# Second attention of a two-layer decoder: row sums of queries by keys from products with ones

### What does this kernel compute?

```python
s = jnp.einsum('bihd,bjhd->bhij', k, k) * scale
s = jnp.where(strict, s, -jnp.inf)
...
L = p * beta.transpose(0, 2, 1)[..., None]
A = L + jnp.eye(T, dtype=L.dtype)[None, None]
u = jax.scipy.linalg.solve_triangular(A, v.transpose(0, 2, 1, 3), lower=True)
sc = jnp.einsum('bihd,bjhd->bhij', q, k) * scale
causal = idx[:, None] >= idx[None, :]
sc = jnp.where(causal, sc, -jnp.inf)
attn = jax.nn.softmax(sc, axis=-1)
o = jnp.einsum('bhij,bhjd->bihd', attn, u).reshape(B, T, HID)
return o @ Wo
```

### Which lines change?

The exponentials of queries by keys no longer write row sums. For every head, `attend` makes, ahead of the two products with the solution into bank 7, two products of the same shape into bank 6, with a constant in place of the solution: 16 columns of ones and 16 of zeros, in the order that the head's parity asks for. Every row of the head's 16 in bank 6 then holds its row sums, already turned and spread. The inversion, spreading, turning and copy of the row sums go; VectorE takes the reciprocal of bank 6 just ahead of weighing the outputs. The next batch's solve waits for that reciprocal instead of ScalarE's copy.

```diff
-        o_product, o_ready, den_ready, den_turned, den_out, wo_product, added = (
-            sem("o_product"), sem("o_ready"), sem("den_ready"), sem("den_turned"), sem("den_out"), sem("wo_product"),
-            sem("added"))
-        diag_out, scaled, u_zeroed = sem("diag_out"), sem("scaled"), sem("u_zeroed")
+        o_product, o_ready, den_ready, wo_product, added = (
+            sem("o_product"), sem("o_ready"), sem("den_ready"), sem("wo_product"), sem("added"))
+        diag_out, scaled, u_zeroed, ones_set = sem("diag_out"), sem("scaled"), sem("u_zeroed"), sem("ones_set")
...
-        den = tmp("den", [P, 2, 2, HN, TPB], F32)
+        den = tmp("den", [P, 2, HN, TPB], F32)
+        one_of_two = tmp("one_of_two", [P, 4 * HD], F32)
...
-        INVERT_DEN, TURN_DEN, OUT_DEN, WEIGH_O, PROJECT, ADD = 35, 36, 37, 40, 41, 41
+        WEIGH_O, PROJECT, ADD = 40, 41, 41
...
                 pool.memset(u[:], 0.0).then_inc(u_zeroed, 1)
+                pool.memset(one_of_two[:], 0.0).then_inc(ones_set, 1)
+                pool.wait_ge(ones_set, 1)
+                pool.memset(one_of_two[:, 0:HD], 1.0).then_inc(ones_set, 1)
+                pool.memset(one_of_two[:, 3 * HD:4 * HD], 1.0).then_inc(ones_set, 1)
+                pool.wait_ge(ones_set, 3)
...
-                            pe.wait_ge(den_out, b)
+                            pe.wait_ge(den_ready, b)
...
                 def attend(b, heads):
                     if heads[0] == 0:
+                        pe.wait_ge(ones_set, 3)
                         pe.wait_ge(u_out, 16 * (b + 1))
...
                         at = S * (h // 8)
-                        pe.matmul(k.ps[rows, 7, at:at + S], u_padded(0, h), a[:, h, 0:S], start=h < 8 and h % 2 == 0,
-                                  stop=False, skip_group_check=True)
-                        last = pe.matmul(k.ps[rows, 7, at + P:at + S], u_padded(1, h), a[:, h, S:S + P], start=False,
-                                         stop=True, skip_group_check=True)
+                        ones = one_of_two[:, 2 * HD * (h % 2):2 * HD * (h % 2 + 1)]
+                        for bank, left in ((6, (ones, ones)), (7, (u_padded(0, h), u_padded(1, h)))):
+                            pe.matmul(k.ps[rows, bank, at:at + S], left[0], a[:, h, 0:S], start=h < 8 and h % 2 == 0,
+                                      stop=False, skip_group_check=True)
+                            last = pe.matmul(k.ps[rows, bank, at + P:at + S], left[1], a[:, h, S:S + P], start=False,
+                                             stop=True, skip_group_check=True)
                     if heads[-1] == HN - 1:
                         last.then_inc(o_product, 1)
-
-                def turn_den(b):
-                    pe.wait_ge(den_ready, b + 1)
-                    for c in range(KC):
-                        for t in range(TPB):
-                            last = pe.transpose(k.ps[:, 6, (c * TPB + t) * P:(c * TPB + t + 1) * P],
-                                                ot[:, c, t * P:(t + 1) * P], k.ident[:])
-                    last.then_inc(den_turned, 1)
...
                         for t, cols in ((0, slice(0, P)), (1, slice(P, E1COLS))):
+                            sums = {"accum_out": den[:, b % 2, head + i, t:t + 1]} if kind == KK else {}
                             last = act.activation(e[:, at % 2, i, cols], bank[:, cols], ACT.Exp,
-                                                  bias=nmax[:, kind, head + i, t:t + 1],
-                                                  accum_out=den[:, kind, b % 2, head + i, t:t + 1])
+                                                  bias=nmax[:, kind, head + i, t:t + 1], **sums)
...
                 for step in range(LAST):
-                    done = due(step, OUT_DEN)
-                    if done >= 0:
-                        act.wait_ge(den_turned, done + 1)
-                        act.activation(ot[:].rearrange("p c s -> p (c s)"), k.ps[:, 6, :], ACT.Copy).then_inc(den_out, 1)
...
-                def invert_den(b):
-
-                    link(dve.reciprocal(rden[:], den[:, QK, b % 2, :, :]))
+                def weigh_o(b):
+
+                    dve.wait_ge(o_product, b + 1)
                     if b >= 1:
                         dve.wait_ge(wo_product, b)
-                    for t in range(TPB):
-                        last = dve.tensor_copy(
-                            ot[:, :, t * P:(t + 1) * P].rearrange("p c (h d) -> p c h d", h=8),
-                            rden[:, :, t:t + 1].rearrange("p (c h) o -> p c h o", c=KC).broadcast_to([P, KC, 8, HD]))
-                    last.then_inc(den_ready, 1)
-
-                def weigh_o(b):
-
-                    dve.wait_ge(den_out, b + 1)
-                    dve.wait_ge(o_product, b + 1)
                     flat = ot[:].rearrange("p c s -> p (c s)")
+                    dve.reciprocal(flat, k.ps[:, 6, :]).then_inc(den_ready, 1)
+                    dve.wait_ge(den_ready, b + 1)
                     dve.tensor_tensor(flat, k.ps[:, 7, :], flat, ALU.mult).then_inc(o_ready, 1)
```

More of the change, by code:

```diff
@@ L1578, in _ @@
                         attend(b, heads)
-                    if due(step, TURN_DEN) >= 0:
-                        turn_den(due(step, TURN_DEN))
                     if due(step, TURN_S) >= 0:
@@ L1645, in factors @@
                     dve.wait_ge(exped, PAIRS1 * b + HN // 2)
-                    link(dve.reciprocal(rden[:], den[:, KK, b % 2, :, :]))
+                    link(dve.reciprocal(rden[:], den[:, b % 2, :, :]))
                     s = srow[:, b, :, :]
@@ L1764, in _ @@
                         invert(b, steps)
-                    if due(step, INVERT_DEN) >= 0:
-                        invert_den(due(step, INVERT_DEN))
                     if due(step, WEIGH_O) >= 0:
```

### What does the profiler show before the change?

How to read it: one execution, slowest core, us unless ns; L and a number is a source line. 1 busy time by engine, 2 the same in 40 slices (tenths; PEclk the granted TensorE clock), 3 DMA queues, 4 the chain that set the end, 5 groups by cost and what they waited for, 6 DMA issues and landing times. The chain is left out here.

```text
span 1075.5 us, 20423 instructions
## 1 busy us (share of the span) xinstructions
PE 837.8 (78%) x6998; PEld 584.6 (54%) x7011; DVE 631.4 (59%) x1605; ACT 414.9 (39%) x1146; POOL 324.3 (30%) x539
## 2 busy tenths in 40 slices
PE   7899513999999999919676598897763614999997
PEld 4799413566666666617454475565542404555554
DVE  3478497355344444235348356476684395788887
ACT  2443121333333333313688355465500043454444
POOL 0200101345544444324458243342000000344442
PEclk9999765999999999958899658588666755999999
DMA  4000271367554632234946450301202031243441
GB/s 148 6 2 1 72 233 47 93 150 190 115 150 103 149 51 46 35 91 63 165 86 70 79 91 11 71 3 36 46 2 40 2 107 59 74 126 123 131 121 49
DMA packets 99498, 87.05 MB, mean 81 GB/s; under 512 B 54198, under 2 KB 88118, under 8 KB 99158
## 3 DMA queue, kind: packets, MB, share of 16 engines
q1 hardware_dynamic: 90390, 73.22, 27.4%
q0 software_dynamic: 9024, 12.71, 6.9%
HBM read 61.85 MB, written 15.93 MB: 72 GB/s over the span
## 5 line engine op out<-in xcount | busy, mean ns | idle before, releaser
L873 PE MATMUL ps<-e_w,e_xgt 128*128 x376 | 158.2, 544 | 1.4 <-ACT e_xgt L924 1.4
L1597 ACT ACTIVATE a_e<-ps,a_nmax 128x128 f32<-128x128 f32 (+1 forms) x256 | 104.4, 423 | 98.9 <-DVE a_nmax L1640 98.2
L1640 DVE TENSOR_REDUCE a_nmax<-ps 128x2 f32<-128x256 f32 (+1 forms) x128 | 65.4, 552 | 76.7 <-PE ps L1454 76.0
L1880 POOL TENSOR_TENSOR e_wb<-e_staged,one 128x768 bf16<-128x768 f32 x44 | 64.6, 1467 | 133.3 <-PE ps L1972 133.3
L822 POOL DMA_INDIRECT e_total<-e_y,e_ids x47 | 74.6, 1586 | 76.1 <-ACT e_y L941 34.7
L814 POOL DMA_INDIRECT e_xg<-e_rows,e_ids x47 | 51.8, 1101 | 131.2 <-DVE e_ids L1030 125.1
L894 PE MATMUL ps<-e_w,e_ht 128*128 x376 | 89.5, 381 | 1.5 <-ACT e_ht L933 0.8
L873 PEld LDWEIGHTS ps<-e_w,e_xgt 128*128 128x128 f32 x376 | 68.3, 192 | 40.4 <-issue 38.1
L1466 PE MATMUL ps<-ident,a_e 128*128 128x128 f32 x384 | 70.4, 333 | 24.1 <-ACT a_et L1617 23.0
L2019 ACT ACTIVATE e_sg<-ps 128x512 bf16<-128x512 f32 x96 | 57.3, 597 | 77.6 <-PE ps L1989 66.5
L1027 DVE COPY e_id_back<-ps 128x2 f32<-128x2 f32 x47 | 7.5, 159 | 134.8 <-PE ps L852 134.8
(11 more groups left out here) (275 smaller groups left out, 1698.4 us busy)
## 6 DMA issues: line engine op xcount, KB each, us to landing
e_staged<-in_e_w SPq DMA_DIRECT2D x48, 384.0 KB, 3.0
a_lt<-a_et SPq DMA_DIRECT2D x54, 128.0 KB, 5.7
e_w<-in_e_gate SPq DMA_DIRECT2D x16, 384.0 KB, 3.7
e_w<-in_e_up SPq DMA_DIRECT2D x16, 384.0 KB, 4.7
e_w<-in_e_down SPq DMA_DIRECT2D x16, 384.0 KB, 4.9
a_lt<-a_dqk SPq DMA_DIRECT2D x18, 128.0 KB, 5.4
a_de<-a_dg SPq DMA_DIRECT2D x16, 128.0 KB, 6.0
a_blk<-a_de SPq DMA_DIRECT2D x4, 512.0 KB, 4.7
```

Source lines behind the costliest of these rows:

```text
L873: last = pe.matmul(k.ps[:, 2 * (b % 2) + m, 0:H0], xgt[:, b % 2, c, :], w[:, bass.ds(expert_of[b] % W0RING, 1), at:at + H0].rearrange("p a ...
L1597: last = act.activation(e[:, at % 2, i, cols], bank[:, cols], ACT.Exp, bias=nmax[:, kind, head + i, t:t + 1], accum_out=den[:, kind, b % 2 ...
L1640: dve.tensor_reduce(nmax[:, kind, head:head + 2, t], pair[:, :, cols], AX.X, ALU.max, negate=True)\
L1880: pool.tensor_tensor(self.w[:, j, :], self.staged[:, j, :], self.k.one[:].broadcast_to([P, WCOLS]), ALU.mult)\
```

### How fast was the old version?

| what | value |
|---|---|
| time, median of 3 runs | 1078.21 us (1072.3 to 1078.26) |
| profiled execution, its time and its span | 1077.23 us, 1075.5 us |
| TensorE / VectorE / ScalarE / GpSimd busy over the span | 78% / 59% / 39% / 30% |
| the stage's exponentials | first at 520.4 us, last at 778.1 us |
| `attend` products | first at 647.3 us, last at 852.6 us |
| L1597 accumulator reads of ScalarE | 256, median 205 ns |
| L1550 turns of the row sums | 16, median 273 ns |
| TensorE's longest waits for the inverses (a_xtri) in 669 to 728, 728 to 783 and 783 to 842 us | 2.4, 4.1 and 13.2 us |

### Faster or slower?

Slower: a run takes 2.5% more time than it did.

The changed kernel takes 1101.87 us against 1075.47 us for the kernel before (medians of four runs each), a ratio of 1.0248 (95% interval 1.0207 to 1.0288). Timed once more, it took 1100.84 against 1070.67 us, a ratio of 1.0266 (1.0224 to 1.0309). It is slower by about 2.5%. The ratios are estimates over the fast runs alone, so they need not equal the quotient of two medians.

The account below looks back on a forecast made before the run. The prediction took TensorE as the bound where the attention products run. Its terms, 6.1 + 5.5 + 0 + 6.1 + 3.5 + 1 - 3, summed to +19 us, giving 1097 us, range 1086 to 1108.

Parts of the forecast that it names:

- The products with ones: Beside the output products on TensorE: 16 x 0.42 = 6.7 us a batch, less 0.6; +6.1, +5.5, 0, +6.1 by batch.
- Batch 2's products: Beside VectorE's inversions, with TensorE nearly empty behind them until the inverses come back: about 0 us at the end.
- The reciprocal of 512 elements: On VectorE, ahead of weighing the outputs: estimated at 3.5 us, from 6.5 ns an element in smaller forms.
- the forecast of +1 us in all: Batches 0 and 1: the reciprocal runs while the inverses travel, which TensorE already awaits; about +1 us is left.
- The reciprocal in the tail: Batch 3, behind the last products: the reciprocal's time counts whole there, +3.5 us.
- ScalarE's eight query steps of batch 0: Dropped accumulator reads, each holding up the next exponential by about 0.1 us: -3 us.
- The other side: Added products keep the full clock into the solve, 32 query steps give 13 us: near 1066 us; chance of faster 0.05.

### Why the time came out 26 us longer

The main cause is the products with ones themselves, and within them their place. With one wide filling product a batch in place of all of them, and the reciprocal kept, the kernel took 1078.9 us against 1070.9 before (ratio 1.004); with them, 1100.8 against 1070.7 (1.027). With the same products only reordered, so that more neighbours write different PSUM rows, it took 1084.8 against 1070.9 (1.011).

The prediction said 1097 us, 1086 to 1108, and the time is 1101.9. The direction and the bound, TensorE where the output products run, were right. The window that the prediction read for it (647 to 669 us, TensorE busy for 18.56 of 22) does not hold only waits of fractions of a microsecond: its last 3.2 us are the wait for the weighing, behind the products, and ahead of that TensorE's waits come to 0.2 us. Point by point:

- **The products with ones, put at 0.42 us a head and 6.1 us a batch net of the four removed turns: this term was mis-sized.** The stretch from a batch's first to its last product grew by 9.2 us in each of batches 0, 1 and 3 (16.8 to 26.0, 16.9 to 26.1, 9.1 to 18.3 us). The 0.42 us came from a stretch of ten heads, in which eight ran two by two. Two neighbouring heads share 32 PSUM rows (heads 0 and 1, 2 and 3, and so on). Neighbours on different rows go together, two heads in 0.68 us; neighbours on the same rows go one behind the other, 0.65 us each. The change put all four products of a head, on the same rows, next to each other.

  Count as one slot a pair of products that runs alone, or two that run side by side. Step by step (three heads, three, three, three, four) that gives 2+2+2+2+3 = 11 slots a batch before and 5+5+5+5+7 = 27 after; at 0.65 us that is 10.4 us more, and 9.8 with the transposes of the row sums gone, near the 9.2 measured. In the tail, where no scores stand between the steps, it is 10 and 25 slots, which gives 9.1 by the same sum. Against the kernel without products with ones, whose tail took 7.7 us, the ones cost (18.3 - 7.7)/16 = 0.66 us a head in the changed kernel. With the order changed they cost (15.2 - 7.7)/16 = 0.47 us, near the forecast price: that price needs neighbours on different rows, and the change as made gave few of them.

  The Trainium skill, "TensorE: Matmul & The Clock Gate", says in the table of "Why this matters for your kernels" that small outputs put at different 32-row starts in PSUM each land in a distinct column group, and gives a speedup for packing them; the trace agrees, with two products on different rows starting together at 862.60 us. On the same rows, one pair started at 863.27 us and the next at 863.92. Part 3 of that page of the Trainium skill, on packing small matmuls, says that matmuls keep program order; the traces agree, as the same products took less time when issued in another order.
- **Batch 2's products cost nothing: right.** They lie beside VectorE's inversions and ahead of the wait for the inverses; from the last step of scores to batch 3's first product pass 67.9 us before and 67.4 after, although the stretch grew from 10.0 to 18.9 us.
- **The reciprocal of 512 elements at 3.5 us: right in size, 3.35 us.** A copy of the same bank takes 0.69 us. The Trainium skill, "VectorE: DVE Perf Modes", in its walkthrough of the 8-slice pipeline, says that a reciprocal runs a hardware divide with a repeat count of 8; no run here shows the divide itself, and the reciprocal took about five times as long as the copy. For batches 0 and 1 the forecast of +1 us in all, the rest being hidden behind the wait for the inverses, held in kind: with the copy in its place TensorE left batch 0's weighing 2.7 us sooner (it waited 4.2 us in place of 6.9) and then waited 3.4 us for the inverses. In size it came out at -1.1 us for both in this trace: steps 40 to 44 took 23.7 us for 23.4 before, steps 56 to 60 23.2 for 24.6.
- **The reciprocal in the tail, put at +3.5 us: short by 1.6.** From the last product to the projection's end it took 7.96 us in place of 2.85. TensorE idled 4.18 us behind the reciprocal, and the projection then took 3.78 us in place of 1.99: its granted clock was 0.50, the lower of the two levels. With the copy TensorE idled 1.51 us and the projection took 1.99 us at 1.00.
- **ScalarE's eight query steps of batch 0, put at -3 us for dropping their row sums: the timed runs show no gain.** They brought steps up to 1.5 us forward by step 17; then VectorE waited 1.5 us longer for GpSimd's half of the inverse and step 18 began at 50.8 us in place of 50.9. The waits of VectorE in 563 to 580 us, before and after (us in total, times, longest):

```profile
DVE a_prod L1684 <- POOL a_inv L1349: 1.5, 1, 1.5
```

```profile
DVE a_prod L1678 <- POOL a_inv L1349: 3.0, 1, 3.0
```

  The kernel before with that part of the change alone took 1077.8 against 1070.9 us: not faster. Further on, steps 18 to 35 took 73.4 us with that part alone, 72.9 in the changed kernel and 75.8 before, at granted clocks of 0.71, 0.74 and 0.66; whether the lighter exponentials had a share in this stays open.
- **The other side, a kernel faster through a kept clock and lighter exponentials,** did not come. The clock in the solve moved between traces with no change of its work: steps 44 to 48 took 12.7 us in one trace of the changed kernel, at a granted clock of 1.00, and 16.7 in another.

The products' stretches add 27.6 us in the exposed batches and the tail's end 5.1; the stage's end moved by 27.7 us. The difference, 5.0 us, came in the main from a solve of batch 0 that ran 2.9 us shorter ahead of any added product (steps 18 to 35), from steps 60 to 63, 1.1 us shorter, and from the waits for the inverses: steps 43 to 44 and 59 to 60 took 8.9 us less, and the steps with the weighing ahead of them, 40 to 43 and 56 to 59, 7.8 us more. The granted clock was higher in both of the shorter stretches of solves, 0.74 for 0.66 and 0.84 for 0.50; what raised it was not separated. Behind the stage the unchanged rest of the program took 3.3 us less in these two traces. So that the total came within 5 us of the forecast is in part luck: the products, the tail and ScalarE's steps together came out some 14 us above the forecast, and about half of that was given back where the prediction had not looked. How much of the reciprocal's 4.5 us in the tail reaches the timed end stays open, since a copy in its place moved the median by only 1.0 us.

### What carries over to other kernels?

When small products are added beside existing ones, look in the timeline at whether neighbours run side by side before taking a price per product: records with the same start mean that the rate holds only as long as neighbours write different PSUM rows. Put the products of one row group apart, bank by bank rather than head by head; here the kernel took 1084.8 us with that order against 1100.8 without it, 16 us less, of which the shorter stretches of the products account for 11.5. A gain on an engine counts only up to the next wait behind it, so follow it to that wait first: the lead of 1.5 us that ScalarE's lighter steps gave ended at step 18, in a wait for GpSimd.

### What was not expected of the hardware?

Two products on the same 32 PSUM rows took 0.65 us each in a row, while two on different rows took 0.68 us together. An idle stretch of 4.18 us on TensorE was followed by a projection at half clock (3.78 us), one of 1.51 us by the same projection at full clock (1.99 us). The length of the idle stretch does not settle it alone: in batch 2 of the kernel before, the projection behind 3.64 us of idle time ran at full clock (1.99 us), and with ScalarE's part of the change alone, behind 3.41 us, at half clock (3.78 us).
